# Split experts' inner layer to f32, mask addition to TensorE, and new layouts in a two-layer attention kernel

## The edit

Layer 0's mask is added in PSUM by one matmul of four heads' columns, ahead of the scores and again ahead of the transposed scores; VectorE then takes the maxima of four heads with one reduction, and GpSimd's multiplication goes. The maxima are turned by a TensorE matmul and copied out by ScalarE, so one DMA takes the place of four. LayerNorm's end moves from ScalarE to VectorE, and rows without a key are handled through the variance's epsilon. The value bias is folded into the output bias, and layer 0's values are copied by ScalarE. The experts' second matrix takes f32 activations, on one half of the rows for each of two experts, in place of two f16 parts of each. Inputs and weights come in layouts with one contiguous row for each partition, the small vectors in one array; the queries are written to DRAM once and not twice, and read twice. The layer-0 mask row of the keys is set once on chip. All five order strings are written anew; they are left out below.

```diff
...
     "cnt X0 F1_2 down",
-    "X1 V",
-    "S1 rec1 up0",
+    "X1 V M0",
+    "S1 rec1 up0 fold",
     "v0 q1 rec0 rec2 rec7",
     "q0 k1 O1 rec5 loss",
-    "k0 F1_1 F1_3 F2 T3 hd0 rec4",
+    "k0 F1_1 F1_3 F2 T3 hd0 rec4 M1",
...
-        wd2h = sb("wd2h", [P, E, D], F16)
-        wd2l = sb("wd2l", [P, E, D], F16)
-        bks = sb("bks", [P, KD], F32)
...
+        wd2s = sb("wd2s", [P, E // 2, D], F32)
...
-            "k0": [(wk[0][:], rows(wk0)), (bks[:], col(bk0))],
...
+            ("k0", wk[0][:], halves(wk0)),
+            ("q0", wq[0][:], halves(wq0)),
+            ("v0", wv[0][:], halves(wv0)),
+            ("columns", cols[:], columns),
+            ("lens", lens_i[:], lens),
+            ("ffn", w1_ld, w1),
+            ("ffn", w2_ld, w2),
+            ("o0", rows_b[:].rearrange("p n d -> p (n d)"), both),
+            ("o0", wo[0][:], halves(wo0)),
...
                 ((k_high if j else q_high)[l]).done(sp, p)
                 ((k_low if j else q_low)[l]).done(sp, p)
-                if j:
-                    sp.dma_start(scr[l][1][p].rearrange("m (part d) h t -> (d h) m part t", part=2), packed[l][1][:])\
-                        .then_inc(scr_written[l][1], 16)
-                    return
-                twice = scr[l][0][p].rearrange("m (part c d) h t -> c (d h) m part t", part=2, c=2)
-                for c in range(2):
-                    sp.dma_start(twice[c], packed[l][0][:]).then_inc(scr_written[l][0], 16)
-
+                sp.dma_start(scr[l][j][p].rearrange("part m d h t -> (d h) (part m) t"), packed[l][j][:].rearrange("p part m t -> p (part m) t"))\
+                    .then_inc(scr_written[l][j], 16)
...
             def maxima(l, p, b):
-                m_turned[l].done(sp, p, b)
+                m_rows[l].done(sp, p, b)
                 q_rows_set.done(sp, ring(l, p))
-                for n in range(4):
-                    t0 = b * P + 32 * n
-                    sp.dma_start(qs[MASK_ROW + 1:MASK_ROW + 3, ring(l, p), :, t0:t0 + 32],
-                                 mrows[32 * n:32 * n + 32, l, b]).then_inc(m_landed[l][b], 16)
+                sp.dma_start(qs[MASK_ROW + 1:MASK_ROW + 3, ring(l, p), :, b * P:b * P + P], mrows[:, l, b])\
...
             def mask_bias(p):
                 all_col.done(pool, p)
                 mask_q.done(pool, p)
-                max_done[0].done(pool, p - 2)
-                for b in range(PB):
-                    nc.gpsimd.tensor_scalar(bias0[:, p % 2, b], mqf[:, b], allc[:, b:b + 1], NEG, ALU.subtract,
-                                            ALU.mult).then_inc(bias_ready.sem, 1)
+                s_ready[0].done(pool, p - 2)
+                nc.gpsimd.tensor_tensor(hide_q[:, p % 2], mqf[:], allc[:].unsqueeze(2).to_broadcast([P, PB, P]),
...
-            def apply_mask(p, j):
-                exp_done[0].done(pool, p, j)
-                keep_ready.done(pool, p)
-                blk = pT[:, j].rearrange("p (a t) -> p a t", a=4)
-                nc.gpsimd.tensor_tensor(blk, blk, keep[:, p % 2, j // 4].unsqueeze(1).to_broadcast([P, 4, P]),
-                                        ALU.mult).then_inc(masked.sem, 1)
 
...
-            def normalise(s, p, b):
-                shift_ready[s].done(act, p)
-                T_ready[s].done(act, p - 1)
-                nc.scalar.activation(xn[:, s, b], xr[:, p, b], ACT.Identity, bias=shift[:, s, b:b + 1],
-                                     scale=rstd[:, s, b:b + 1]).then_inc(normed[s].sem, 1)
...
+            def copy_v(l, p):
+                v_ready[l].done(act, p)
+                mix_ready[l].done(act, p - 1)
                 if p == 0:
                     act.wait_ge(ones_set, 3)
-                for b in range(PB):
-                    ins = nc.scalar.activation(v2[1][:, b, :, 0:HD],
-                                               bank["v1"][:, b * D:b * D + D].rearrange("p (h d) -> p h d", h=H),
-                                               ACT.Copy)
-                ins.then_inc(v1_copied.sem, 1)
+                nc.scalar.activation(v2[l][:, :, :, 0:HD].rearrange("p b h d -> p (b h) d"),
+                                     bank[f"v{l}"][:].rearrange("p (n d) -> p n d", d=HD), ACT.Copy)\
+                    .then_inc((v1_copied if l else v0_copied).sem, 1)
+
+
+            def copy_max(l, p, b):
+                m_turned[l].done(act, p, b)
...
             def hd_relus(p, j):
                 hd_ready.done(act, p, j)
-                act.wait_ge(weights_passed, 6)
-                if j:
-                    hd_low.done(act, p, 1)
-                else:
-                    hd_low.done(act, p - 1)
+                loaded["columns"].done(act, 0)
                 rec_ready.done(act, p - 1, 2 * j + 1)
                 for m in range(2):
-                    nc.scalar.activation(hd[:, m], bank[f"hd{j}"][:, m * T:m * T + T], ACT.Relu, scale=H_DOWN,
-                                         bias=bd1s[:, 2 * j + m:2 * j + m + 1]).then_inc(hd_relu.sem, 1)
-                for m in range(2):
-                    hd_relu.done(act, p, 4 * j + m)
-                    for s in range(2):
-                        half = slice(R * s, R * s + R)
-                        ins = nc.scalar.activation(hs[half, 2 * (2 * j + m) + s], hd[half, m], ACT.Copy)
-                    ins.then_inc(hd_relu.sem, 1)
+                    n = 2 * j + m
+                    nc.scalar.activation(hd[:, n], bank[f"hd{j}"][:, m * T:m * T + T], ACT.Relu,
+                                         bias=column("bd1")[:, n:n + 1]).then_inc(hd_relu.sem, 1)
 
...
-
-
-            def shifts(s, p):
+                if s % 2:
+                    nc.vector.tensor_scalar(veps[:, s], mv[:, s, :, 1], EPS, None, ALU.add).then_inc(veps_ready[s].sem, 1)
+                    return
+                if s:
+                    dve.wait_ge(len_steps, 5)
+                else:
+                    any_col.done(dve, p)
+                nc.vector.tensor_tensor(veps[:, s], mv[:, s, :, 1], len_eps[:, PB * p:PB * p + PB] if s else eps0[:],
+                                        ALU.add).then_inc(veps_ready[s].sem, 1)
+
+
+            def normalise(s, p, b):
                 pow_done[s].done(dve, p)
-                if s % 2 == 0:
-                    if s == 0:
-                        any_col.done(dve, p)
-                        kept = anyc[:]
-                    else:
-                        dve.wait_ge(len_steps, 4)
-                        kept = lenpos[:, PB * p:PB * p + PB]
-                    nc.vector.tensor_tensor(rstd[:, s], rstd[:, s], kept, ALU.mult).then_inc(shift_ready[s].sem, 1)
-                    shift_ready[s].done(dve, p, 0)
-                nc.vector.scalar_tensor_tensor(out=shift[:, s], in0=mv[:, s, :, 0], scalar=-1.0, in1=rstd[:, s],
-                                               op0=ALU.mult, op1=ALU.mult).then_inc(shift_ready[s].sem, 1)
+                T_ready[s].done(dve, p - 1)
+                nc.vector.tensor_scalar(xn[:, s, b], xr[:, p, b], mv[:, s, b, 0:1], rstd[:, s, b:b + 1], ALU.subtract,
+                                        ALU.mult).then_inc(normed[s].sem, 1)
...
-                masked.done(dve, p - 2)
-                nc.vector.scalar_tensor_tensor(out=keep[:, p % 2].rearrange("p b t -> p (b t)"), in0=src, scalar=P - 0.5,
-                                               in1=mtb[:].rearrange("p b t -> p (b t)"), op0=ALU.is_gt,
-                                               op1=ALU.is_ge).then_inc(keep_ready.sem, 1)
+                st_ready[0].done(dve, p - 2)
+                nc.vector.scalar_tensor_tensor(out=hide_k[:, p % 2].rearrange("p b t -> p (b t)"), in0=src, scalar=P - 0.5,
+                                               in1=mtb[:].rearrange("p b t -> p (b t)"), op0=ALU.is_lt,
...
-            def values0(p):
-                v_ready[0].done(dve, p)
-                loaded["v0"].done(dve, 0)
-                mix_ready[0].done(dve, p - 1)
-                for b in range(PB):
-                    ins = nc.vector.tensor_tensor(v2[0][:, b, :, 0:HD],
-                                                  bank["v0"][:, b * D:b * D + D].rearrange("p (h d) -> p h d", h=H),
-                                                  bvb[:].rearrange("p (h d) -> p h d", h=H), ALU.add)
-                ins.then_inc(v0_copied.sem, 1)
+            def fold_bias():
+                fold_ready.done(dve, 0)
+                loaded["o0"].done(dve, 0)
+                nc.vector.tensor_tensor(rows_b[:, 0], bank["fold"][:, 0:D], rows_b[:, 0], ALU.add)\
...
             def maximum(l, p, j):
                 b, half, s = j // 4, j % 4 // 2, j % 2
-                S = SB[j % 2]
                 s_ready[l].done(dve, p, j)
                 m_low[l].done(dve, p - 1, b)
-                if l:
-                    nc.vector.reduce_max(mx[:, l, b, half * UH + s:half * UH + s + UH - 1:2],
-                                         S[:].rearrange("p (a t) -> p a t", a=4), AX.X).then_inc(max_done[l].sem, 1)
-                    return
```

(160 more changed lines are left out.)

499 lines of the change are left out of this document (236 added, 263 removed), and 7 rows, old and new, of the table _ARGS.

## What the kernel has to compute

```python
# layer 0
x = x + xattn0(layernorm(x), ctx)       # scores where(mask == 0, -1e9), softmax, out @ w_o + b_o; value = ctx @ w_v + b_v
h = relu(layernorm(x) @ quantize(W1).T + b1)
x = x + h @ quantize(W2).T + b2
# layer 1
x = x + xattn1(layernorm(x), ctx)       # keys beyond valid_len masked, no biases
z = layernorm(x)
base = z @ W_base + b_base
h = relu(einsum('btd,edh->ebth', z, Wd1) + bd1)      # 8 experts, inner width 64
recon = einsum('ebth,ehd->ebtd', h, Wd2) + bd2
losses = mean((recon - z[None]) ** 2, axis=(2, 3))
idx = argmin(losses, axis=0)                         # one expert for each sample
a = relu(z @ Wa_down[idx] + ba_down[idx])
out = x + base + a @ Wa_up[idx] + ba_up[idx]
```

## The kernel as it stood

| | us |
|---|---|
| time, median of 3 runs | 273.13 (272.7 to 273.94) |
| span of the profiled execution, slowest core (4) | 268.3 |
| spans of the 8 cores | 262.1 to 268.3 |
| TensorE matmul busy | 209.9 (78%) |
| VectorE busy | 211.3 (79%) |
| ScalarE busy | 160.6 (60%) |
| GpSimd busy | 151.3 (56%) |

### Profiler output for the unedited kernel

How to read it: one execution, slowest core, us unless ns; L and a number is a source line. 1 busy time by engine, 2 the same in 40 slices (tenths; PEclk the granted TensorE clock), 3 DMA queues, 4 the chain that set the end, 5 groups by cost and what they waited for, 6 DMA issues and landing times.

```text
span 268.3 us, 5607 instructions; the slowest of 8 cores (262.1 to 268.3 us)
## 1 busy us (share of the span) xinstructions
PE 209.9 (78%) x1884; PEld 168.6 (63%) x1884; DVE 211.3 (79%) x704; ACT 160.6 (60%) x385; POOL 151.3 (56%) x153
## 2 busy tenths in 40 slices
PE   0583842989869897869979999899898898775952
PEld 0462721868758686658758788788677676553631
DVE  3445696889999999997795777789999997968721
ACT  8127450450668746784661595577887997697711
POOL 4860234766868877876933453234555666675520
PEclk9996775579979999999958999999999999999777
DMA  5798769781656337706403332463000211112021
GB/s 122 191 265 270 191 136 218 82 260 46 165 127 161 98 85 105 156 4 189 88 1 118 81 84 81 121 158 82 1 3 1 65 42 31 29 39 61 1 81 56
DMA packets 34702, 27.45 MB, mean 102 GB/s; under 512 B 10225, under 2 KB 31474, under 8 KB 34674
## 3 DMA queue, kind: packets, MB, share of 16 engines
q1 hardware_dynamic: 34162, 25.52, 39.4%
q0 software_dynamic: 512, 1.58, 2.1%
HBM read 19.62 MB, written 7.34 MB: 101 GB/s over the span
## 4 chain that ended last, share of the span: by engine, by line
DVE 34%; PE 31%; issue 10%; DMA 9%; ACT 9%; POOL 4%; SPq 2%; POOLq 0%; ACTq 0%; DVEq 0%
DVE psum L1019 6%; DMA ctxT<-in_ctx 5%; DVE hs L1114 5%; PE psum L1234 4%; PE psum L1222 4%; PE psum L1287 4%; ACT dif L870 3%; PE psum L1260 3%; PE psum L1299 3%; DVE shift L943 3%; POOL pT L672 3%; DVE dif L1122 3%; PE psum L1273 2%; PE psum L1335 2%; DVE mx L1019 2%
## 5 line engine op out<-in xcount | busy, mean ns | idle before, releaser
L803 ACT ACTIVATE pT<-psum 128x512 f32<-128x512 f32 x64 | 35.9, 595 | 36.5 <-PE psum L1273 36.3
L672 POOL TENSOR_TENSOR pT<-pT,keep 128x512 f32<-128x512 f32 x32 | 43.5, 1380 | 12.7 <-ACT pT L803 11.7
L703 POOL TENSOR_TENSOR dif<-xT,bd2s 128x512 f32<-128x512 f32 x32 | 34.0, 1081 | 8.9 <-ACT dif L870 7.2
L1260 PE MATMUL psum<-ks,qs 65*128 65x128 f16 x256 | 26.4, 241 | 13.9 <-DVE mx L1019 6.4
L1019 DVE CUSTOM_DVE_ANT_0 psum<-psum,bias 128x128 f32<-128x128 f32 x128 | 32.4, 320 | 2.7 <-PE psum L1260 2.7
L1260 PEld LDWEIGHTS psum<-ks,qs 65*128 65x128 f16 x256 | 19.0, 107 | 20.4 <-DVE mx L1019 9.6
L731 ACT ACTIVATE xn<-xr,shift,rstd 128x256 f32<-128x256 f32 x32 | 17.8, 594 | 19.9 <-DVE shift L943 19.7
L870 ACT ACTIVATE dif<-dif 128x256 f32<-128x256 f32 x64 | 25.8, 406 | 5.5 <-DVE dif L1122 5.2
L657 POOL TENSOR_TENSOR rstd<-veps,mhalf 128x2 f32<-128x2 f32 x16 | 11.3, 709 | 30.8 <-DVE veps L928 23.4
L1273 PE MATMUL psum<-qs,ks 67*128 67x128 f16 x256 | 23.2, 225 | 5.3 <-DMA qs<-mrows 2.1
L1222 PE MATMUL psum<-ctxT,wk 128*128 128x256 f32 x64 | 20.5, 477 | 6.0 <-DMA ctxT<-in_ctx 6.0
(11 more groups left out here) (113 smaller groups left out, 512.2 us busy)
## 6 DMA issues: line engine op xcount, KB each, us to landing
scr<-packed SPq DMA_DIRECT2D x24, 256.0 KB, 2.7
ks<-scr SPq DMA_DIRECT2D x16, 256.0 KB, 4.0
qs<-scr SPq DMA_DIRECT2D x8, 512.0 KB, 4.9
xr<-in_x SPq DMA_DIRECT2D x4, 256.0 KB, 6.4
ctxT<-in_ctx SPq DMA_DIRECT2D x4, 256.0 KB, 5.4
dif<-in_w1t SPq DMA_DIRECT2D x1, 1024.0 KB, 9.3
hhl<-in_w2t SPq DMA_DIRECT2D x1, 1024.0 KB, 13.1
qs<-mrows SPq DMA_DIRECT2D x64, 2.0 KB
```

What stands on the lines that cost most here:

```text
L672: nc.gpsimd.tensor_tensor(blk, blk, keep[:, p % 2, j // 4].unsqueeze(1).to_broadcast([P, 4, P]), ALU.mult).then_inc(masked.sem, 1)
L703: nc.gpsimd.tensor_tensor(dif[:, e % 4], xT3[:, p % 2], bd2s[:, e].unsqueeze(2).to_broadcast([P, KD, T]), ALU.subtract).then_inc(targeted. ...
L803: nc.scalar.activation(pT[:, j], XB[j % 2][:], ACT.Exp, scale=SCALE).then_inc(exp_done[l].sem, 1)
L1260: ins = nc.tensor.matmul(S[:, a * P:a * P + P], qs[0:MASK_ROW + 1, r, h, t0:t0 + P], ks[0:MASK_ROW + 1, r, h, t0:t0 + P], start=True, stop ...
```

## Timing with the edit

Slower: a run takes 46.4% more time than it did.

The kernel after takes 400.6 us (median; 400.15 to 403.12), the kernel before 272.91 us (271.81 to 273.94) beside it. The ratio is 1.4643, with a 95% interval of 1.4557 to 1.4729. The forecast was 251 us, between 240 and 262 us.

The account below looks back on a forecast made before the run. VectorE was taken as the limit from 54 to 108 us, with TensorE becoming it after the change. Savings of 6 us at the start, 8 in layer 0 and 8 in the last third took 22 off 273.13: 251 us, between 240 and 262.

Parts of the forecast that it names:

- The start gives about 6 us: Start of the kernel: contiguous loads and fewer writes were put at 6 us saved.
- VectorE loses 28.8 us for the maxima: Layer 0 on VectorE: maxima costing 32.4 and 17.4 us become 32 reductions of 21.0 us, 28.8 us less.
- 21.4 us for the experts' halves: Experts on VectorE: their low halves, 21.4 us of work, vanish.
- LayerNorm's end costs what the shifts did: VectorE: the shifts, 9.8 us, go; LayerNorm's end, 32 steps estimated at 0.3 us, costs as much.
- VectorE's last full stretch: Later part of the kernel before: VectorE was read as full again for some 27 us from about 188 us on.
- The mask matmuls cost 14 us on TensorE: Layer 0: 64 matmuls of 512 columns at 0.22 us each, 14 us in all, where TensorE has about 7 us free.
- layer 0 gives 8 us and not 28.8: Layer 0's stretch: TensorE becomes the limit, so about 8 us is gained, not VectorE's 28.8 us.
- 22 us in all: Whole kernel: total predicted saving of 22 us off 273.13 us.
- 8 in the last third: Last third of the kernel: the experts' split was put at 8 us saved.
- The named way to no gain: TensorE's full stretches grow by all 14 us of mask matmuls, gaps eat the rest, 275 us; no change 0.03.

## Review

### Why the prediction was wrong

**The main cause.** The change made the kernel slower by the form of three DMAs in each pair and layer, which the prediction did not weigh at all: the stacks, which read queries and keys back from DRAM, laid out by heads. Each of them now reads its source through a leading copy dimension of size 2 and runs on two of the 16 DMA engines. The DMA share is 0.12 to 0.13 while every compute engine is idle, and one pair's 1 MB took 28.09 us. With one DMA for each copy instead, called the stacks mended below, and nothing else changed, the kernel took 257.14 us in place of 400.6. With the leading dimension of 2 put into the keys' stacks of the kernel before, that kernel took 322.42 us and not 277.17, though part of this can be the clock, which was 0.81 in a full stretch of that run and 1.00 in one of the kernel before. By the Trainium skill, DMA: Bandwidth & Descriptors, section "Why a DMA increments its semaphore by 16 and not by 1", the number of engines is the largest one up to 16 that divides the slowest dimension of both sides, and for a DMA issued as these are they are always the lowest-numbered ones. The share agrees with two engines, and it stays at 0.13 from 124 to 128 us, with a queries' and a keys' stack under way together, which agrees with the same two each time. No run here separates the size 2 of the dimension from the repeated read that it makes.

**"The start gives about 6 us by contiguous loads and fewer writes."** This is the step that failed. It is the only term in which the transfers were weighed, by their bytes and rows alone, and for the waits on the stacks the sum had nothing. Bytes and rows did improve, from 34702 to 15866 packets and from 27.45 to 24.66 MB, and the time for one round through DRAM still went from some 8 us (2.7 us for a spill, the write, and 4.9 us for a queries' stack, the read) to 19 to 27 us in the later rounds of the chain and to some 42 us in the worst (13.73 and 28.09 us).

**The damage spread beyond the stacks.** TensorE waited 75.3 us for the stacks and 53.8 us for the maxima's rows. With the stacks mended these became 11.0 and 0.6 us, and a spill landed in 3.1 us instead of 11.5, though spills and maxima were left as they were. A spill issued behind a keys' stack moved most of its bytes in some 2 us and landed after 10.30. With only the queries' stacks mended the kernel still took 359.88 us.

**A second loss came through the clock.** In windows in which TensorE only waited, its granted clock was 0.50, the 1.2 GHz level. Its busy time was 242.2 us in the kernel after and 217.6 us with the stacks mended, for the same 1968 matmuls, at a mean granted clock of 0.792 and 0.952. One matmul of the values (128x256, f32) took 497 ns in the mean and 384 ns. Added up: the two waits differ by 117.5 us between these two kernels (129.1 and 11.6 us) and the busy time by 24.6 us, together 142.1 us of the 143.0 us between their spans, 398.3 and 255.3 us.

**"VectorE loses 28.8 us for the maxima and 21.4 us for the experts' halves, and LayerNorm's end costs what the shifts did."** The direction was right, the sum a little too large. It gives 50 us, and VectorE's busy time fell by 44, from 211.3 to 167.2 us. Layer 0's maxima came down to about 21 us, half of the 42.5 us for all 64 reductions; LayerNorm's end measured 12.9 us for 32 steps of 431 ns where 0.3 us each had been assumed, against 9.8 us for the shifts. One reading was off: VectorE's last full stretch before the change lasts from 181 to 221 us by the page's digits, six slices of 6.7 us, and not some 27 us from 188 on.

**"The mask matmuls cost 14 us on TensorE, so layer 0 gives 8 us and not 28.8."** Mis-sized both ways. The 64 matmuls that add layer 0's mask show 25.6 us of busy time by record (0.38 to 0.42 us each, not 0.22), yet with the stacks mended, leaving them out did not shorten the kernel (259.89 and 261.06 us against 258.31); the mean span over the eight cores fell by 1.6 us. In layer 0 the kernel without them has more idle time and a granted clock of 0.87 to 0.94 instead of 1.00.

**"22 us in all: 6 at the start, 8 in layer 0, 8 in the last third."** With the stacks mended the change is worth 5%, about 15 us (258.31 against 273.18 us), inside the range of 240 to 262 us that had been given. That agreement is in part luck. The transposed scores, layer 0 and then layer 1, in the kernel before (L1273) and with the stacks mended (L1194); the last figures are the first and last start in us:

```profile
L1273 PE MATMUL psum<-qs,ks x128: 216/219/314, 47.1 to 128.8; 67*128 67x128 f16 x128
L1273 PE MATMUL psum<-qs,ks x128: 216/219/230, 146.3 to 217.8; 67*128 67x128 f16 x128
L1194 PE MATMUL psum<-qs,ks x128: 217/218/229, 51.2 to 130.4; 67*128 67x128 f16 x128
L1194 PE MATMUL psum<-qs,ks x128: 217/219/231, 137.4 to 212.0; 67*128 67x128 f16 x128
```

Up to the first of them the mended kernel is 4.1 us later and not 6 earlier, through layer 0 it gains 2.5 us and not 8, and from there to the end 14.6 us (124.9 us against 139.5). Together that is the 13.0 us between the spans, 268.3 and 255.3 us. As the orders were written anew, other work lies between these marks too, so they show where the time was gained and not which part of the change gained it; no run takes the parts alone. So even without the stacks the terms were wrong one by one, and their sum was nearly right. The stacks turned a gain of 15 us into a loss of 128. The named way to no gain, TensorE's full stretches growing by 14 us, was not what happened.

### What to carry to other kernels

Read the outermost dimension of every DMA that a change rewrites, on both sides, before counting its bytes. A broadcast put in front as a dimension of 2 cost 143 us here, and the cure was one DMA for each copy. Where TensorE waits on DMA while the DMA share sits at a small constant, as at 0.12 to 0.13 here, look for transfers that run on few engines; the culprit may be the DMA ahead of the one that is waited for.

### What the runs showed that was not expected

- Transfers that the stacks' form doesn't touch took nearly four times as long: a spill of 256 KB landed after 11.5 us with the two-engine stacks ahead of it, and after 3.1 us without.
- Removing 64 matmuls from a stretch in which TensorE was busy 25 of 27 us saved nothing on the slowest core and 1.6 us in the mean of the eight. TensorE waited more between its steps, and its granted clock went from 1.00 to between 0.87 and 0.94. By the Trainium skill, TensorE: Matmul & The Clock Gate, Part 1, the clock is gated by how busy the engine has lately been; these windows agree.
